# Scores over 65 and 67 rows, probabilities as the stationary operand, and half of the expert weights loaded later

## The edit

The stacked operands move to row 0 for both halves and become separate tiles (units) of one arena, so that the queries' scores contract over 65 rows and the keys' over 67 (before: 62 and 64). The second key block is 128 columns wide in the keys' scores, and the first query tile 128 wide in the queries'. In the value product the probabilities are the weights and V with its column of ones is what moves, so the output has the tokens on partitions; it is normalised by VectorE out of PSUM (`y_norm`), and the copy and the transpositions of before (`y_out`, `y_turn`) are gone. The constant rows come by DMA in place of two memsets. Of the w13 weights, 5 slots of 10 are loaded during the attention and 5 after it, where the operands lay.

```diff
-LEFT = P // 2
-STACK = LEFT - 2
+STACK = 3 * D
+Q_ROWS = P // 2 + 1
+K_ROWS = Q_ROWS + 2
...
-PARTS_W = [("w13", k, range(q, q + 2)) for k in range(KC) for q in range(0, WAYS, 2)] + \
+PARTS_W = [("w13", slot, None) for slot in range(W13_EARLY)] + \
           [("w2s", k, range(EXPERTS, WAYS)) for k in range(2)] + \
+          [("w13", slot, None) for slot in range(W13_EARLY, WAYS)] + \
           [("w2", k, range(q, q + 4)) for k in range(2) for q in range(0, EXPERTS, 4)]
...
-    return -5 + 5 * n if n < EARLY_W else STEPS * B + 8 + 2 * (n - EARLY_W)
+    return -5 + 8 * n if n < EARLY_W else STEPS * B + 1 + 2 * (n - EARLY_W)
...
+                for stage, name, b in pieces(step):
+                    if name in ("y_norm0", "y_norm1"):
+
+                        u = int(name[-1])
+                        dve.wait_ge(S["pv_done"], HEADS * b + PAIRS * (u + 1))
+                        if u == 0 and b:
+                            dve.wait_ge(S["t_full"], T_TURN["back", "n_turn", b - 1] + 1)
+                        link(VE.reciprocal(rden[:, :, :], YV[:, :, :, D]))
+                        VE.tensor_tensor(yn[:, :, u * P:(u + 1) * P].rearrange("p t (h d) -> p t h d", h=PAIRS),
+                                         YV[:, :, :, 0:D],
+                                         rden[:, :, :].unsqueeze(3).to_broadcast([P, TILES, PAIRS, D]), ALU.mult)\
+                          .then_inc(S["y_norm"], 1)
...
-                r = slice(64 * c, 64 * c + LEFT)
                 for j in range(2):
                     at = pair * T + j * P
-                    ko, qo = (b % 2) * PAIRS * T + at, (b % 2) * QSW + at
-                    last = M(ST[n % 2][:, j * T:(j + 1) * T], KS[r, ko:ko + P], QS[r, qo:qo + T], start=False,
-                             stop=(j == 1), skip_group_check=True)
+                    last = M(ST[n % 2][:, j * T:(j + 1) * T - j * P], unit(1, b, c)[0:K_ROWS, at:at + P],
+                             unit(0, b, c)[0:K_ROWS, at:(pair + 1) * T], start=False, stop=(j == 1), skip_group_check=True)
...
-                r = slice(64 * c, 64 * c + STACK)
                 for e in range(2):
                     at = (2 * pp + e) * T
-                    ko, qo = (b % 2) * PAIRS * T + at, (b % 2) * QSW + at + t * P
-                    last = M(bk[:, e, :], QS[r, qo:qo + P], KS[r, ko:ko + T], start=False, stop=(e == 1),
-                             skip_group_check=True)
+                    last = M(bk[:, e, 0:(t + 1) * P], unit(0, b, c)[0:Q_ROWS, at + t * P:at + (t + 1) * P],
+                             unit(1, b, c)[0:Q_ROWS, at:at + (t + 1) * P], start=False, stop=(e == 1), skip_group_check=True)
...
-                yq = Y[QUAD * quad:QUAD * quad + VW, :].rearrange("p (g q) -> p g q", g=2)[:, o // 4 % 2, :]
-                M(yq, V[:, b % VBUF, 0, o, :], PR[:, n % 3, 0:T], start=True, stop=False, skip_group_check=True,
-                  tile_position=(0, QUAD * quad))
-                M(yq[:, P:T], V[:, b % VBUF, 1, o, :], PR[:, n % 3, T:T + P], start=False, stop=True, skip_group_check=True,
-                  tile_position=(0, QUAD * quad)).then_inc(S["pv_done"], 1)
+                if pair == 0 and n:
+                    pe.wait_ge(S["y_norm"], n // PAIRS)
+                late, early = YV[:, 1, pair, :], YV[:, 0, pair, :]
+                M(late, PR[:, n % 3, P:T], V[:, b % VBUF, 0, o, :], start=True, stop=False, skip_group_check=True)
+                M(late, PR[:, n % 3, T:T + P], V[:, b % VBUF, 1, o, :], start=False, stop=True, skip_group_check=True)
+                M(early, PR[:, n % 3, 0:P], V[:, b % VBUF, 0, o, :], start=True, stop=True, skip_group_check=True)\
+                    .then_inc(S["pv_done"], 1)
...
-                if name in ("y_turn0", "y_turn1"):
-                    t = int(name[-1])
-                    pe.wait_ge(S["y_out"], 2 * b + 2)
-                    for g in range(4):
-                        last = TR(TB[:, g * P:(g + 1) * P], ysb[:, g, t * P:(t + 1) * P], ident_f[:, :])
-                    last.then_inc(S["t_full"], 1)
```

More of the change, by code:

```diff
@@ L32 @@
 PAIRS = HEADS // 2
-LEFT = P // 2
-STACK = LEFT - 2
+STACK = 3 * D
+Q_ROWS = P // 2 + 1
+K_ROWS = Q_ROWS + 2
+UNIT = PAIRS * (2 * P)
 VW = D + 1
-QUAD = 32
 VBUF = 3
@@ L65 @@
 MAXIMA_AT = {"m_turn0": -5, "m_turn1": 5}
-BACK_AT = {"y_out0": 9, "y_out1": 17, "spread": 18, "y_turn0": 19, "n_turn0": 22, "y_turn1": 23, "proj0": 24,
-           "n_turn1": 24, "proj1": 27, "stats": 28, "norm": 29, "h2_turn": 31, "gate": 33, "g_turn": 34, "route": 34,
+BACK_AT = {"y_norm0": 10, "y_norm1": 18, "spread": 18, "n_turn": 20, "proj0": 22, "proj1": 25, "stats": 28, "norm": 29, "h2_turn": 31, "gate": 33, "g_turn": 34, "route": 34,
            "rank": 36, "send0": 38, "send1": 38, "send2": 41, "send3": 39}
-BACK_LAST = {"y_out0": 9, "y_out1": 19, "spread": 18, "y_turn0": 19, "n_turn0": 19, "y_turn1": 21, "proj0": 21,
-             "n_turn1": 21, "proj1": 22, "stats": 22, "norm": 23, "h2_turn": 24, "gate": 25, "g_turn": 26,
+BACK_LAST = {"y_norm0": 10, "y_norm1": 18, "spread": 18, "n_turn": 19, "proj0": 20, "proj1": 21, "stats": 22, "norm": 23, "h2_turn": 24, "gate": 25, "g_turn": 26,
              "route": 26, "rank": 27, "send0": 27, "send1": 29, "send2": 28, "send3": 28}
@@ L82 @@
 JOBS = STEPS * B + 4
-PARTS_W = [("w13", k, range(q, q + 2)) for k in range(KC) for q in range(0, WAYS, 2)] + \
+W13_COLS = KC * 2 * HIDDEN
+W13_EARLY = 5
+PARTS_W = [("w13", slot, None) for slot in range(W13_EARLY)] + \
           [("w2s", k, range(EXPERTS, WAYS)) for k in range(2)] + \
+          [("w13", slot, None) for slot in range(W13_EARLY, WAYS)] + \
           [("w2", k, range(q, q + 4)) for k in range(2) for q in range(0, EXPERTS, 4)]
-EARLY_W = sum(what != "w2" for what, _, _ in PARTS_W)
+EARLY_W = W13_EARLY + 2
 POOL_LAST = [0, 2, 5]
@@ L143, in turns @@
     return {piece: n for n, piece in enumerate(order)}
-T_TURN = turns("h_turn", "qk_turn0", "qk_turn1", "m_turn0", "m_turn1", "y_turn0", "y_turn1", "n_turn0", "n_turn1",
-               "h2_turn", "g_turn", "rank")
+T_TURN = turns("h_turn", "qk_turn0", "qk_turn1", "m_turn0", "m_turn1", "n_turn", "h2_turn", "g_turn", "rank")
 A_TURN = turns("qkv0", "qkv1", "proj0", "proj1")
@@ L189, in program @@
         wmod_sb = wstage[:, :, :]
-        mod4 = sb("mod4", [B, 4 * C])
         modT = sb("modT", [P, 4, B])
@@ L195, in program @@
         gate_p = two("gate", [P, KC, EXPERTS])
-        w13_p = two("w13", [P, KC, WAYS * 2 * HIDDEN])
+        ARENA = W13_EARLY * W13_COLS + 4 * UNIT
+        arena_p = two("arena", [P, ARENA])
         w2s_p = two("w2s", [HALF, 2, SHARED * C])
@@ L210, in program @@
         qk_p = two("qk", [P, 4 * T])
-        QSW = PAIRS * T + P
-        QS = sb("QS", [P, 2 * QSW], F32R)
-        KS = sb("KS", [P, 2 * PAIRS * T], F32R)
         rowmax = sb("rowmax", [P, TILES, HEADS])
@@ L216, in program @@
         PR = sb("PR", [P, 3, 3 * P])
+        mod4 = PR[0:B, :, :].rearrange("p n q -> p (n q)")[:, 0:4 * C]
         ysb = sb("ysb", [P, 4, T])
-        rden = sb("rden", [P, HEADS])
-        yn = sb("yn", [P, C])
-        y_p = two("y", [P, KC, P])
+        rden = sb("rden", [P, TILES, PAIRS])
+        yn = sb("yn", [P, TILES, C])
+        y_p = two("y", [P, KC, T])
         spread = sb("spread", [P, 3, C])
@@ L223, in program @@
         delta = sb("delta", [P, C])
+        negone = delta[0:K_ROWS - STACK, 0:T]
         rows = sb("rows", [P, NTILES, ROW])
@@ L262, in program @@
         hf = rb[:, :]
-        g8 = yn[0:EXPERTS, :]
+        g8 = ysb[0:EXPERTS, 0, :]
         padrow = gb_bc[:, :, :].rearrange("p b n -> p (b n)")[:, 0:ROW]
@@ L272, in h2, with unit @@
             return whole.rearrange("p (k q) -> p k q", k=KC)
-        w2_p = [KS[0:HALF, 0:2 * EXPERTS * C], QS[0:HALF, 0:2 * EXPERTS * C]]
-        w2_v = [w[:, :].rearrange("p (k n) -> p k n", k=2) for w in w2_p]
+        def unit(which, b, c):
+            lo = W13_EARLY * W13_COLS + (2 * (b % 2) + c) * UNIT
+            return arena_p[which][:, lo:lo + UNIT]
+        w2_at = WAYS * W13_COLS
+        w2_v = [w[0:HALF, w2_at:w2_at + 2 * EXPERTS * C].rearrange("p (k n) -> p k n", k=2) for w in arena_p]
         XR, XT, YR = 10, 3, 3
@@ L294, in program @@
         Y = bank("Y")
+        YV = Y[:, 0:TILES * PAIRS * VW].rearrange("p (t h w) -> p t h w", t=TILES, h=PAIRS)
         TB = bank("TB")
@@ L300, in program @@
         S = {n: sem(n) for n in """ld_const ld_c ld_wmod ld_wmod_late ld_ident ld_x0 ld_x ld_qkv ld_proj ld_gate ld_part0 ld_part1
-            pad_ready xs_clear consts_ready vones_ready ones_ready y_clear stack_const chain_v chain_p
+            pad_ready xs_clear consts_ready vones_ready ones_ready y_clear fixed_even fixed_odd chain_v chain_p
             c_exp c_silu mod_done mod_copied mod_ready modt_full modT_ready wqkv_hi wqkv_ready
@@ L304, in program @@
             h_ready rope_added qk_hi stack0_even stack0_odd stack1_even stack1_odd sq_full sq_free m_hi
```

(104 more changed lines are left out.)

3 lines of the change are left out of this document (removed).

## The computation

```python
h = layernorm(x) * (1 + ca) + sa
q, k, v = split(h @ w_atten.T)            # 16 heads of 16, rope on q and k
att = softmax(where(causal, q @ k.T / 4, -inf))
x = x + ga * ((att @ v) @ w_proj.T)
h = layernorm(x) * (1 + cb) + sb
p, e = top_k(softmax(h @ gate_w.T), 2)
y = sum over the 2 experts: p * ((silu(h @ w1[e].T) * (h @ w3[e].T)) @ w2[e].T)
y = y + (silu(h @ sw1.T) * (h @ sw3.T)) @ sw2.T
x = x + gb * y
```

## Baseline

| | us |
|---|---|
| median of 3 runs | 359.38 (353.03 to 361.88) |
| span of the profiled execution | 360.4 |
| TensorE matmul busy | 314.1 (87%) |
| TensorE weight loads busy | 207.0 (57%) |
| VectorE busy | 205.1 (57%) |
| ScalarE busy | 115.0 (32%) |
| GpSimd busy | 76.0 (21%) |
| chain that ended last, share of TensorE | 72% |

### Profiler output for the unedited kernel

One profiled execution on the slowest core, in us unless ns is written; L12 is line 12 of the kernel. 1 busy time (PEld: TensorE's weight loads), 2 busy tenths in 40 slices (PEclk: granted clock), 3 DMA queues, 4 the chain that ended last, 5 costly groups with the idle time before them and its releaser, 6 DMA issues.

```text
span 360.4 us, 5522 instructions
## 1 busy us (share of the span) xinstructions
PE 314.1 (87%) x1709; PEld 207.0 (57%) x1709; DVE 205.1 (57%) x565; ACT 115.0 (32%) x283; POOL 76.0 (21%) x89
## 2 busy tenths in 40 slices
PE   6488879999999989999999979994877999999910
PEld 3252445545655556655555544543866999999910
DVE  4865565424364545664556351244878687777437
ACT  1212021312233332343233231333273455555500
POOL 3521110100110101110401003010255124444453
PEclk9999895555899999999999995796998999999965
DMA  7994918914136930059303301020032322442064
GB/s 235 337 333 105 136 42 152 223 60 141 59 108 112 161 99 0 5 76 155 131 19 82 85 0 64 1 84 0 2 99 87 87 78 89 138 120 73 15 177 172
DMA packets 29973, 37.33 MB, mean 104 GB/s; under 512 B 4067, under 2 KB 24804, under 8 KB 29946
## 3 DMA queue, kind: packets, MB, share of 16 engines
q1 hardware_dynamic: 24234, 28.89, 34.6%
q0 software_dynamic: 1872, 4.23, 3.3%
q10 hardware_dynamic: 3840, 3.86, 3.3%
HBM read 16.60 MB, written 14.86 MB: 87 GB/s over the span
## 4 chain that ended last, share of the span: by engine, by line
PE 72%; DVE 15%; DMA 5%; issue 3%; SPq 2%; ACT 2%; POOL 1%; ACTq 0%; POOLq 0%; DVEq 0%
PE Y L1084 10%; PE ST L1029 10%; PE ST L1051 8%; PE SQ L1072 7%; PE A L1029 5%; PE Y L1029 5%; PE Y L1086 4%; PE ST L998 4%; PE SQ L1066 3%; PE TB L1029 2%; SPq L415 2%; PE ST L1045 2%; DVE xn L695 2%; PE SQ L1207 2%; DMA wstage<-in_wproj 2%
## 5 line engine op out<-in xcount | busy, mean ns | idle before, releaser
L836 DVE TENSOR_REDUCE rowmax<-SQ 128x2 f32<-128x256 f32 (+1 forms) x64 | 35.4, 556 | 59.9 <-PE SQ L1072 59.9
L573 ACT ACTIVATE PR<-ST 128x384 f32<-128x384 f32 x64 | 31.0, 491 | 78.6 <-PE ST L1051 78.6
L1084 PE MATMUL Y<-PR,V 128*17 128x256 f32 x128 | 42.1, 418 | 0.0
L1072 PE MATMUL SQ<-KS,QS 62*128 62x256 f32 x128 | 36.0, 366 | 0.0
L1051 PE MATMUL ST<-QS,KS 64*128 64x256 f32 x128 | 35.2, 358 | 0.0
L1051 PEld LDWEIGHTS ST<-QS,KS 64*128 64x128 f32 x128 | 21.1, 206 | 15.8 <-issue 15.8
L535 POOL DMA_INDIRECT ys<-V,target x23 | 22.3, 971 | 26.5 <-DVE target L981 22.6
L1072 PEld LDWEIGHTS SQ<-KS,QS 62*128 62x128 f32 x128 | 21.6, 211 | 9.6 <-issue 3.7
L494 POOL DMA_INDIRECT xs<-rows,slot x16 | 16.0, 1003 | 49.7 <-DVE slot L803 46.2
L1086 PE MATMUL Y<-PR,V 128*17 128x128 f32 x128 | 26.3, 293 | 0.0
L510 POOL TENSOR_TENSOR ra<-ra,rb 128x256 f32<-128x256 f32 x8 | 7.7, 963 | 85.6 <-DVE rb L881 85.6
(11 more groups left out here) (246 smaller groups left out, 700.7 us busy)
## 6 DMA issues: line engine op xcount, KB each, us to landing
wstage<-in_w SPq DMA_DIRECT2D x14, 352.0 KB
xs<-gb_bc SPq DMA_DIRECT2D x9, 520.0 KB, 9.1
xs<-gb_bc ACTq DMA_DIRECT2D x7, 520.0 KB, 3.2
QS<-qk_hi SPq DMA_DIRECT2D x16, 128.0 KB, 4.4
KS<-qk_hi SPq DMA_DIRECT2D x16, 128.0 KB, 4.9
spread<-mods SPq DMA_DIRECT2D x4, 384.0 KB, 5.8
PR<-xs SPq DMA_DIRECT2D x11, 130.0 KB, 2.1
wstage<-in_wmod SPq DMA_DIRECT2D x1, 1024.0 KB, 7.1
```

Source lines behind the costliest of these rows:

```text
L573: nc.scalar.activation(PR[:, n % 3, :], ST[n % 2][:, 0:3 * P], ACT.Exp, scale=D ** -0.5)\
L836: VE.tensor_reduce(rowmax[:, t, col:col + 2], src, AX.X, ALU.max).then_inc(S["sq_free"], 1)
L1072: last = M(bk[:, e, :], QS[r, qo:qo + P], KS[r, ko:ko + T], start=False, stop=(e == 1), skip_group_check=True)
L1084: M(yq, V[:, b % VBUF, 0, o, :], PR[:, n % 3, 0:T], start=True, stop=False, skip_group_check=True, tile_position=(0, QUAD * quad))
```

## On the chip

Run time went up by 12.4%.

| | before | after |
|---|---|---|
| median of 4 runs, us | 359.31 (353.03 to 361.88) | 399.33 (397.67 to 405.44) |
| span of the profiled execution, us | 360.4 | 397.5 |
| TensorE matmul busy, us | 314.1 | 292.4 |
| mean granted clock | 0.889 | 0.717 |
| start of the first keys' score matmul, us | 62.0 | 111.9 |

The ratio of after to before is 1.1243, 95% interval 1.1128 to 1.1357: 12% slower. The two spans differ by 37.1 us. By the starts in the table, the loop begins 49.9 us later, lasts 160.9 us in place of 177.4 (16.5 less), and what follows it takes 3.7 us more.

The account below looks back on a forecast made before the run. TensorE was taken to bound the kernel; savings of 18 us at full clock, 13 at half clock and 5 for transpositions, less about 4, 4 and 3 given back, net 25 to 28 us: likeliest 333 us, range 318 to 350.

Parts of the forecast that it names:

- The sum: Whole kernel: 18 us saved at full clock, 13 at half clock, 5 for transpositions, less costs; net 25 to 28 us.
- 46 of 64 steps at the full clock: Attention loop: some 46 steps at full clock save 0.4 us each, some 18 at half clock 0.7 each.
- Scores over more than 64 rows: Attention loop step: each score pair 0.43 to about 0.27 us, mask matmuls 0.21 to about 0.13, in all 0.45 us.
- The value product's own cost: Attention loop step: six records at an estimated 0.11 to 0.13 us, 0.65 to 0.8 us in all, no change.
- The rival that it would need 1.25 us: Value product: f32 weight loads cost 0.21 us at full clock, late parts hold up experts, 364 us; slower by over 2%: 0.06.
- What was to be given back: Costs set against the savings: about 4 us normalising, 4 us late weight parts, 3 us waits for the maxima.
- VectorE's normalising from PSUM: Between pairs of heads: normalising on VectorE costs about 4 us.
- The waits for the maxima: Attention loop: shorter steps that wait for the maxima cost 3 us.
- The late expert weights: Beside the shared experts: five weight parts that now land there cost 4 us.
- the eight transpositions: Attention output: its eight transpositions, removed by the change, save an estimated 5 us.
- The small chance that was given to a slower kernel: Whole kernel: slower by over 2%, chance 0.06; strongest path was dear f32 weight loads and late parts, 364 us.
- The record read for the prediction: First work of the run: records with 128 weight columns and 4 moved, starting at most 0.21 us apart over 16.

## Looking back

### Why the prediction was wrong

The forecast was 333 us, in a range of 318 to 350; 399.33 was measured. It was right that the scores would get cheaper over more than 64 rows. It left out a cost of 44 us, the filling of the constant rows before the loop, and took the clock for given, which cost 24 us.

**What decided the outcome: the fixed rows.** The change fills the constant rows of the score operands by four DMAs of 17 or 19 rows, where two memsets did it before. They are small, 272 and 304 KB, so 1,152 KB in all, but they ran on about one DMA engine: the mean busy share of the 16 engines was 0.07 at 23 to 24 GB/s, and 1,152 KB at 24 GB/s are some 49 us. Everything behind them in SyncE's queue waited, the stacked operands too, and TensorE stood idle for 58.5 us; the loop began 49.9 us late. With the same rows moved in transfers of 16 rows and of one, and nothing else changed, the engines' busy share was 1.17 or 1.18, so all of them were busy, while mostly these rows moved, at 108 to 113 GB/s, the loop began 6 us late, and the kernel took 354.7 us in place of 398.5 (over all runs, 357.92 and 399.33). The Trainium skill states the rule in "DMA: Bandwidth & Descriptors", section "Why a DMA increments its semaphore by 16 and not by 1": a transfer runs on the largest number of engines up to 16 that divides the slowest dimension of both sides. 17 and 19 leave only 1, and the trace agrees: a share of 0.07 of the 16 engines is 1.1 engines. The sum had no term for this step at all, though the change names it: it followed the loop and skipped what has to be there before the loop can begin.

**The steps at the full clock.** The prediction took 46 of 64 steps at the full clock, from the trace of before, where about 53 were. That step failed: 24 were. From 200 to 270 us the clock was 0.50 while TensorE was busy for 67.97 of 70 us. A step costs 1.34 us at the full clock and 2.51 at the half, so 22 steps more at the half clock are 26 us, by estimate. The cause is the new value product: with its old form put back (its copy and transpositions with it), and the transfers of 16 rows kept, the kernel took 330.79 us against 354.7, at a clock of 1.00 from 150 to 200 us against 0.50. Waits do not explain it, since the kernel with the old value product waits no less inside its loop: the waits of TensorE listed there come to 7.8 us, those of the other to 6.5. With the new form kept and three warming matmuls of 512 columns a step in place of one of 256, the clock was 0.97 in that stretch and the time 343.89 us, in one run. So the value product in 17-column records is shorter at the full clock (0.57 us, where the old form took 0.76), and dearer in the kernel, since the loop around it falls to the half clock near waits that the old form passes, and stays there for long. The old form is not immune: in the kernel before, TensorE was busy for 35.00 of 35 us from 62 to 97 us at a mean clock of 0.56. Which property of the new records matters, their 17 columns or their weight loads, the runs do not separate.

The Trainium skill, "TensorE: Matmul & The Clock Gate", section "HAM oscillation — how this bites in real kernels", describes a matmul kernel that falls to the half clock at its waits for DMA. One fall in the kernel after is of that kind: it came at 155.3 us, in a wait of TensorE of 2.40 us for the stacked operands that had begun at 153.8. Another is not: at 196 us the chain of waits goes through 5.65 us of the same transfers, but TensorE itself worked through nearly all of them and stood idle for 0.35 us, and its clock still fell, so that the next pair of 17-column records took 0.59 us, as at the half clock:

```profile
195.59 0.28 PE L1079 MATMUL SQ<-mask_b,ident_b 128*128 128x256 bf16 x1 [0.35 <-DMA arena_lo<-qk_lo]
...
196.31 0.59 PE L1097 MATMUL Y<-V,PR 128*128 128x17 f32 x2
```

Inside the loop of that kernel the clock came back twice, at 134.9 and 172.4 us, during the qkv products of 512 and 256 columns or within 1 us of their end; from 196 to 288 us no product of 512 columns ran, and it stayed at 0.50. Whether the qkv products brought it back was not tried. That a busy TensorE then stays at 0.50 is this case's own measurement.

**Scores over more than 64 rows: right, and a little under-sized.** The forecast was that a pair falls from 0.43 to about 0.27 us and the mask matmuls from 0.21 to 0.13, in all 0.45 us a step. Measured at the full clock: 0.18 for the keys' pair, 0.24 for the queries' in its long half, and 0.12 for the queries' mask matmul; that of the keys took 0.11 already before. With the old value product put back, which leaves the scores as the only difference of the step, a plain step took 1.64 us where it had taken 2.15, 0.51 less. Whether it is the weight load that no longer stands bare is my reading; the runs show only the times.

**The value product's own cost: right in kind.** About 0.65 to 0.8 us a step was forecast, no change against the 0.76 of before; 0.57 was measured, and the warming matmul behind it fell from 0.21 to 0.12 us too, which the forecast did not have. The rival that it would need 1.25 us did not come about at the full clock; at the half clock it is 1.10.

**What was to be given back.** VectorE's normalising from PSUM held TensorE for 0.2 us, not 4. The waits for the maxima, put at 3 us, were 2.8 us in the kernel after and 1.8 before, 1 us more. The late expert weights were put at 4 us. With the old value product and the weights still loaded late, what follows the start of the last keys' score took 127.1 us (202.2 to 329.3) where it took 121.0 before (239.4 to 360.4), 6 us more. That is the right size, but the runs do not separate the weights from the routing work that a shorter loop leaves for the end.

In sum: 398.5 us as changed (399.33 over all its runs), 354.7 without the one-engine transfers, 330.79 with the old value product as well. That last number is 7% under the time before (ratio 0.9273, interval 0.9168 to 0.9378), and is what the scores over 65 and 67 rows, with their narrower blocks, are worth with the late weights aboard. That it lies near the 333 forecast for the whole change is partly luck: the kernel that reached it lacks the new value product and the constant rows' transfers as changed, and has the eight transpositions that the forecast had counted as 5 us saved. The gain from the scores was there, and the two left-out costs, 44 and 24 us, were larger. The small chance that was given to a slower kernel stood for another path, dear weight loads and late experts.

### What to carry to other kernels

Read a change for what must be done before the first step, and look at the row count of each new DMA: here 17 and 19 rows moved at 24 GB/s and cost 44 us, and in an in-order queue everything behind them pays. A matmul form that shortens the step at the full clock may lower the clock itself, here for 24 us; price a new loop at both levels, and after the change look at the granted clock of the loop before looking for lost time elsewhere. Where a kernel is busy at the half clock, a run with added warming matmuls tells in one look whether it can be had at the full clock, but the dose must be raised before the answer "no" is believed: here 256 more columns a step left the clock as it was, and 1,280 more brought it back.

### What the hardware showed that was not expected

- Transfers of 17 and 19 rows with 272 and 304 KB moved at 23 to 24 GB/s, with a mean busy share of the 16 DMA engines of 0.07, and held up the issue of later transfers in the same queue: entries of 11.55 to 13.48 us, where others take 0.4 to 2.6. In transfers of 16 rows and single rows, the share was 1.17 or 1.18 and the rate 108 to 113 GB/s.
- TensorE can be busy for 67.97 of 70 us and stay at 1.2 GHz. 256 more warming columns a step left it there (0.57 from 150 to 200 us, where the fall came some us later); 1,280 more brought 0.97.
- With the new value product, the clock fell about 1 us after idle stretches of TensorE of 0.35 and 0.39 us, though one of 0.51 us some 8 us earlier had passed without a fall; with the old one it stayed at 1.00 through an idle stretch of 1.27 us.
- At the full clock, a pair of f32 records that loads 128 columns of weights and moves 17 takes 0.22 us, 0.11 each; at the half clock 0.43, 0.21 each. The record read for the prediction had at most 0.21 us, in the first 10 us of the run.
- At the full clock, a pair of f32 score records of 256 columns takes 0.43 us over 62 rows and 0.24 us over 65 rows. The same warming matmul of 256 columns takes 0.21 us behind the old value product and 0.12 us behind the new one.
